# Making the low f16 parts of the experts' inner values on VectorE instead of GpSimd

**Trace summary.** How to read it: one execution, slowest core, us unless ns; L and a number is a source line. 1 busy time by engine, 2 the same in 40 slices (tenths; PEclk the granted TensorE clock), 3 DMA queues, 4 the chain that set the end, 5 groups by cost and what they waited for, 6 DMA issues and landing times. The chain is left out here.

```text
span 949.8 us, 23184 instructions
## 1 busy us (share of the span) xinstructions
PE 878.5 (92%) x6806; PEld 513.1 (54%) x6807; DVE 732.9 (77%) x1530; ACT 529.8 (56%) x1100; POOL 592.8 (62%) x750
## 2 busy tenths in 40 slices
PE   5799999999999999998887889999899999999994
PEld 2233333333333333332322778878778888888873
DVE  7888888998988989898895887668855566665652
ACT  3278787788878788785677656323333333332330
POOL 4423345645656564653343879887999788878773
PEclk9999999999999999998877999999999999999997
DMA  6462252525436162360254685883334333333431
GB/s 219 116 98 70 59 105 73 96 87 107 105 81 142 37 124 82 69 118 16 97 176 152 212 225 153 211 195 46 67 71 58 46 57 53 49 46 58 69 48 20
DMA packets 109547, 92.85 MB, mean 98 GB/s; under 512 B 63817, under 2 KB 102089, under 8 KB 107153
## 3 DMA queue, kind: packets, MB, share of 16 engines
q1 hardware_dynamic: 95776, 72.51, 32.6%
q0 software_dynamic: 13296, 18.23, 11.6%
q10 hardware_dynamic: 384, 0.97, 0.3%
HBM read 49.46 MB, written 37.77 MB: 92 GB/s over the span
## 5 line engine op out<-in xcount | busy, mean ns | idle before, releaser
L1277 DVE TENSOR_REDUCE mx<-bank 128x1 f32<-128x512 f32 x512 | 324.3, 683 | 37.9 <-PE bank L838 34.8
L1165 ACT ACTIVATE arena<-bank 128x512 f32<-128x512 f32 x512 | 277.2, 596 | 64.1 <-PE bank L849 62.1
L1199 ACT ACTIVATE hf<-bank,small 128x256 f32<-128x256 f32 (+1 forms) x312 | 126.9, 451 | 255.2 <-PE bank L1017 226.6
L708 POOL TENSOR_TENSOR hl<-hf,hh 128x256 f16<-128x256 f32 (+1 forms) x312 | 221.4, 1027 | 59.6 <-DVE y_dest L1555 38.1
L1537 DVE CAST hh<-hf 128x256 f16<-128x256 f32 (+1 forms) x312 | 152.9, 526 | 98.8 <-ACT hf L1199 94.2
L1017 PE MATMUL bank<-hh,arena 128*128 128x256 f16 (+1 forms) x1248 | 200.0, 265 | 5.1 <-POOL hl L708 3.9
L838 PE MATMUL bank<-arena 48*128 48x512 f16 x512 | 169.4, 390 | 14.3 <-DVE mx L1277 11.7
L849 PE MATMUL bank<-arena 49*128 49x512 f16 x512 | 165.1, 396 | 11.8 <-ACT arena L1165 6.8
L1017 PE MATMUL bank<-hl,arena 128*128 128x256 f16 (+1 forms) x624 | 163.7, 263 | 0.0
L862 PE MATMUL bank<-arena 128*17 128x512 f32 x1024 | 141.7, 627 | 0.9 <-ACT arena L1165 0.9
L1017 PEld LDWEIGHTS bank<-hh,arena 128*128 x1248 | 121.1, 97 | 30.7 <-issue 11.5
(11 more groups left out here) (228 smaller groups left out, 965.1 us busy)
## 6 DMA issues: line engine op xcount, KB each, us to landing
raw<-in_we SPq DMA_DIRECT2D x16, 1024.0 KB, 5.1
arena<-parts_dram SPq DMA_DIRECT2D x84, 128.0 KB
parts_dram<-arena SPq DMA_DIRECT2D x64, 128.0 KB, 1.8
xs<-in_pads SPq DMA_DIRECT2D x8, 816.0 KB, 7.1
arena<-in_xT SPq DMA_DIRECT2D x8, 512.0 KB, 4.5
arena<-in_x SPq DMA_DIRECT2D x8, 512.0 KB, 6.1
out<-rows SPq DMA_DIRECT2D x8, 512.0 KB, 5.2
arena<-parts_dram SPq DMA_DIRECT2D x24, 64.0 KB, 2.8
```

The lines of the kernel that those rows point to most:

```text
L708: nc.gpsimd.tensor_tensor(hl[which][:, par, m, 0:n], hf[which][:, m, 0:n], hh[which][:, par, m, 0:n], ALU.subtract).then_inc(lo[which], 1)
L1165: nc.scalar.activation(pr[:, s % TT, n, :], b_bank[no % B_RING][:, :], ACT.Exp, scale=SCALE).then_inc(b_read, 1)
L1199: nc.scalar.activation(hf[which][:, m, 0:n], layer[which][m // 2][:, m % 2 * TS:m % 2 * TS + n], ACT.Relu, bias=bias[which][:, bass.ds(e, ...
L1277: V.tensor_reduce(mx[:, g % 2, c, s % TT:s % TT + 1], a_bank[no % A_RING][:, :], X, ALU.max).then_inc(a_read, 1)
```

**Old kernel.**

| | before |
|---|---|
| median time | 958.83 us |
| profiled execution, its own time | 951.65 us |
| span of that execution | 949.8 us |
| TensorE busy (share of the span) | 878.5 us (92%) |
| VectorE busy | 732.9 us (77%) |
| ScalarE busy | 529.8 us (56%) |
| GpSimd busy | 592.8 us (62%) |
| `hl` on GpSimd, 312 operations | 221.4 us, mean 1027 ns |
| `hh` on VectorE, 312 casts | 152.9 us, mean 526 ns |
| TensorE, final layer, waiting for `hl` | 2.0 us, once |

**Reference program.**

```python
topk_w, topk_i = jax.lax.top_k(gate_w, TOP_K)
cw = jnp.sum(jax.nn.one_hot(topk_i, E, dtype=x.dtype) * topk_w[..., None], axis=-2)
h1 = jax.nn.relu(jnp.einsum('bsh,ehm->bsem', x, W1) + b1)
h2 = jax.nn.relu(jnp.einsum('bsem,emn->bsen', h1, W2) + b2)
out_e = jnp.einsum('bsen,enh->bseh', h2, W3) + b3
return jnp.einsum('bseh,bse->bsh', out_e, cw)
```

**Patch.** The pieces of `hl` of layer 1 (`which` 0) from tile 6 on, and of layer 2 (`which` 1) from tile 1 on, are made by VectorE. It makes them in pairs, behind the second and the fourth cast, and waits for its own cast first. GpSimd keeps the pieces of the tiles before, and its waits for the finished result and for the output DMAs.

```diff
+LOWS_FROM = (6, 1)
...
+def low_on_vector(which, i):
+
+    return not isinstance(i, int) or i >= LOWS_FROM[which]
...
         def take_hidden(which, i, par, nth=None):
             n = rows_of(i)
             for m in range(MT):
-                pool.wait_ge(hi[which], i * MT + m + 1)
-                nc.gpsimd.tensor_tensor(hl[which][:, par, m, 0:n], hf[which][:, m, 0:n], hh[which][:, par, m, 0:n],
-                                        ALU.subtract).then_inc(lo[which], 1)
+                if not low_on_vector(which, i):
+                    pool.wait_ge(hi[which], i * MT + m + 1)
+                    nc.gpsimd.tensor_tensor(hl[which][:, par, m, 0:n], hf[which][:, m, 0:n], hh[which][:, par, m, 0:n],
+                                            ALU.subtract).then_inc(lo[which], 1)
                 if which == 1 and m == MT - 2 and not (isinstance(i, int) and i in (0, TILES_MAX - 1)):
                     pool.wait_ge(y_done, i)
                     after(pool, y_out[par], results_of(nth - 1))
+                    if low_on_vector(which, i):
+                        nc.gpsimd.nop(nofuse=True)
...
                 nc.vector.tensor_copy(hh[which][:, par, m, 0:n], hf[which][:, m, 0:n]).then_inc(hi[which], 1)
+                if low_on_vector(which, i) and m % 2 == 1:
+                    if isinstance(i, int) and i == LOWS_FROM[which] and m == 1:
+                        dve.wait_ge(lo[which], i * MT)
+                    for j in (m - 1, m):
+                        dve.wait_ge(hi[which], i * MT + j + 1)
+                        nc.vector.tensor_tensor(hl[which][:, par, j, 0:n], hf[which][:, j, 0:n], hh[which][:, par, j, 0:n],
+                                                ALU.subtract).then_inc(lo[which], 1)
```

**After the run.** Faster: a run takes 1.5% less time than it did.

The change made the kernel faster: 943.47 us (median of 4 runs, 941.82 to 950.72) against 959.64 us (median of 4 runs, 958.25 to 964.02). The ratio is 0.9847 with a 95% interval of 0.9814 to 0.9881, which is 14.7 us of 959.64, between 11.4 and 17.9. In two later series of 13 executions each, the kernel before had medians of 959.45 and 959.76 us, with single executions from 949.04 to 968.82.

A forecast was written before the change was run, and what follows sets the result against it. TensorE was taken to bound the steady turns, GpSimd the turns before, where it also scatters rows to the experts. The terms 5 + 2 + 1.5 - 1 + 1 = 8.5 us gave 950.3 us, range 944.5 to 956.0.

The forecast's parts named there:

- Three turns bound by GpSimd, 5 us: Turns at 669, 682 and 694 us: each loses up to 2.0 us to GpSimd; moving low parts gains about 5 us.
- The mark that TensorE waits for, 2 us: 632 to 644 us: 3.1 us lost as TensorE waits for GpSimd's mark behind its low parts; 2 counted as gain.
- VectorE as a counterweight, -1 us: 656 to 668 us: VectorE, already busy 10.13 of 12 us, takes on low parts and may delay TensorE, costing 1 us.
- The last turns, 1.5 us by taking away the wait in front of the fourth low part: Low part at 930.36 us: no longer waiting for the preceding finished result should give about 1.5 us.
- The turns up to the fifth, 1 us: Turns up to the fifth: a further gain of 1 us or so.
- The strongest way to the other side, near 964 us, if the casts don't shorten: Table-building turns: with unshortened casts VectorE needs 13.5 us and bounds five or six turns; time ends near 964 us.

The follow-up runs named there:

- with half: The kernel after with layer 1's low parts given back to GpSimd, VectorE making those of layer 2 alone; 953.81 us, ratio to the kernel before 0.9945.
- the three kernels with eight: The kernel before (959.64 us), it with half of the output scatters left out (946.24 us), and it with GpSimd's wait behind the fourth low part (960.43 us).
- the six kernels: Before (959.64 us), after (943.47), before with half the output scatters (946.24) or wait moved (960.43), after with layer 2 alone on VectorE (953.81) or spare work (971.69).

**Why the prediction was right in its direction and too small in its sum.**

The main cause: GpSimd's queue held more work than TensorE's turns leave room for, and the change took the low parts out of it. From tile 10 on, GpSimd needed up to 12.5 us a turn (eight low parts, two output scatters, two scatters to the experts) where TensorE needs 10.48. Between two batches of eight low parts, before:

```profile
675.50 1.70 POOL L716 DMA_INDIRECT out<-y,y_dest  x1 [0.16 <-issue]
677.50 1.58 POOL L716 DMA_INDIRECT out<-y,y_dest  x1 [0.30 <-issue]
679.38 0.99 POOL L701 DMA_INDIRECT xs<-sent,slot  x1 [0.30 <-DMA out<-y,y_dest]
680.67 0.97 POOL L701 DMA_INDIRECT xs<-sent,slot  x1 [0.30 <-issue]
```

Tile 10 to 15 fell from 58.66 to 52.20 us, which is TensorE's own pace. From tile 6 to 9 the same queue brought late a mark that TensorE needs once, and that stretch fell from 36.33 to 32.78 us. With the low parts left on GpSimd and half of its output scatters left out, tile 6 to 15 fell as far, from 104.81 to 94.45 us, against 95.16 with the change. So it is the amount of work in GpSimd's queue. With the low parts moved and an equal load of spare work given to GpSimd, the stretch rose to 116.03 us, but there a slowed VectorE had a part in the loss.

- *The time.* Forecast were 950.3 us, in a range of 944.5 to 956.0, and faster with a chance of 0.85. Measured were 943.47 us, 1.0 us under the range. The direction and the main mechanism were right; the sum of 8.5 us was too small against 14.7 us by the timed ratio (11.4 to 17.9) and 12.3 us in the traced turns.
- *Three turns bound by GpSimd, 5 us.* Right: the chain of waits ran through GpSimd from 669 to 708 us, and tile 10 to 13 took 36.64 us and takes 31.24, so 5.4 us less. But the same bound went on after them: the two turns behind brought 1.1 us more, which the sum didn't hold.
- *The mark that TensorE waits for, 2 us.* Mis-sized. Tile 6 to 9 became 3.6 us shorter. The prediction found 3.1 us lost, put them down to the wait and took 2. The wait is about half of the gain: 2.3 us before, 0.4 after. The other half is the clock, which the sum did not hold apart: right behind the wait TensorE's granted clock stood at 1.2 GHz from 634.1 to 637.5 us, and the 72 matmuls that began there took 9.56 us where 72 take 7.86 at 2.4 GHz. Before:

```profile
634.25 9.56 PE bank L1017 x72
```

  After the change no stretch at 1.2 GHz lies between tiles 6 and 15. TensorE ran 109 matmuls from 632 to 644 us instead of 81.
- *VectorE as a counterweight, -1 us.* This step failed in size, and to the good side: TensorE waited for VectorE nowhere between tiles 6 and 15, so the measured cost there is nothing. It was put as 3.4 us of new work a turn, of which quicker casts give back 1.6. The new subtraction does cost 416 ns, as the nearest row had it, but the cast fell from 634 to 301 ns, 2.7 us a turn, so that the net load is 8 x (416 - 333) ns, 0.7 us a turn. In the stretch from 656 to 668 us VectorE was busy 11.46 of 12 us and TensorE ran without a gap. The Trainium skill, page "SBUF — State Buffer", section "Who interferes with whom", says that a VectorE operation with two SBUF inputs, or one such as a cast in a mode that uses both ports, contends with a GpSimd instruction that reads SBUF, and one with at most one SBUF input outside those modes doesn't contend. The traces agree in all three kinds: the cast took 634 ns beside GpSimd's low parts and 301 without, the subtraction 416 ns alone and 676 beside the spare work, and the operation that reads a PSUM bank 419 ns before and after and 410 beside the spare work.
- *The last turns, 1.5 us by taking away the wait in front of the fourth low part.* The size was right (19.69 to 18.23 us from tile 36 to the end), the reason wrong. With that wait alone moved, the end took 20.29 us. The low parts of the last tile stood in GpSimd's queue behind the output scatter of the tile ahead, which waits for an earlier scatter to land. GpSimd's instructions in order of time, before:

```profile
930.94 1.55 POOL L716 DMA_INDIRECT out<-y,y_dest  x1 [0.15 <-issue]
935.35 1.55 POOL L716 DMA_INDIRECT out<-y,y_dest  x1 [2.86 <-DMA out<-y,y_dest]
936.36 2.14 POOL L708 TENSOR_TENSOR hl<-hf,hh 128x128 f16<-128x128 f32 x4
941.66 1.55 POOL L716 DMA_INDIRECT out<-y,y_dest  x1 [3.17 <-DVE y_dest L1555]
```

  and after:

```profile
925.62 1.54 POOL L725 DMA_INDIRECT out<-y,y_dest  x1 [6.16 <-DVE y_dest L1571]
930.27 1.54 POOL L725 DMA_INDIRECT out<-y,y_dest  x1 [3.12 <-DMA out<-y,y_dest]
934.72 1.54 POOL L725 DMA_INDIRECT out<-y,y_dest  x1 [2.91 <-DMA out<-y,y_dest]
```

  Before, the last scatter waited for the last result, which came late by way of those low parts. After, it waits only for the scatter ahead to land, and the three scatters in a row are now what sets the end.
- *The turns up to the fifth, 1 us.* The trace shows 2.3 us to tile 6, but with the wait alone moved, which brought no time, the same stretch was as short (69.87 us). This part isn't shown to be the change's.
- *The strongest way to the other side, near 964 us, if the casts don't shorten.* The run with spare work on GpSimd came to 971.69 us. There the casts took 416 ns and the subtractions 676, the chain of waits ran through VectorE from 668 to 727 us, and tile 9 to 13 took 46.10 us (46.46 before, 41.42 with the change). So the danger was real. With the change alone casts and subtractions together took 717 ns, little more than the cast's 634 before, and it did not come.

**What to carry to other kernels.**

Look for the stretch in which a helper engine's work per round exceeds that of the engine one calls the bound; the average over the span (GpSimd 62% busy here) hides it, and the chain of waits shows it. When elementwise work moves from GpSimd to VectorE, price the move as the new operations less what VectorE's own operations win back once GpSimd is quiet, and move all of it rather than half: with half, VectorE was busy 67.75% of the steady turns, with all 62.02%. Look at the granted clock behind a wait as well: here it cost about as much as the wait. To test whether a queue is too full, take other work out of it; spare work put into it shows less, as it can slow a second engine too.

**What the runs showed of the hardware.**

VectorE's cast of 128x256 from f32 to f16 took, in the steady turns, 301 ns with GpSimd at its scatters only, 470 with four low parts a turn on GpSimd, and 634, 615 and 568 in the three kernels with eight. Beside eight spare subtractions a turn it took 416, so the number of GpSimd's operations alone doesn't set it. The subtraction on VectorE took 416, 660 and (beside spare work) 676 ns. The Trainium skill, page "VectorE: DVE Perf Modes", section "The TRN2 errata — SBUF-src ops pay a fixed extra latency per instruction", gives (N + 151)/0.96 ns for an f32 `tensor_tensor` add of N elements; for 256 that is an estimate of 424 ns, and the 416 ns measured here for an f32 and an f16 input, without GpSimd's arithmetic, agree. GpSimd's output scatters hardly changed with any of it: their means in the steady turns lay between 1550 and 1607 ns in the six kernels.
